# Cross-attention kernel: stacks filled from SBUF, small work moved between steps, triangles after both products, more banks for the last steps

**Profile.** One profiled execution on the slowest core, in us unless ns is written; L12 is line 12 of the kernel. 1 busy time (PEld: TensorE's weight loads), 2 busy tenths in 40 slices (PEclk: granted clock), 3 DMA queues, 4 the chain that ended last, 5 costly groups with the idle time before them and its releaser, 6 DMA issues.

```text
span 480.0 us, 9697 instructions
## 1 busy us (share of the span) xinstructions
PE 391.8 (82%) x3752; PEld 208.2 (43%) x3752; DVE 317.3 (66%) x647; ACT 243.7 (51%) x321; POOL 199.9 (42%) x172
## 2 busy tenths in 40 slices
PE   2803378799999989999999999999999997988750
PEld 1401144355555554545454545454545453543320
DVE  0202186366958995899589958985799589875316
ACT  0500111465566566656665666566656564665641
POOL 8520013315442439243925292529261924053150
PEclk9965595799999999999999999999999997997785
DMA  6579959498638853986297729871888174010002
GB/s 181 139 97 187 197 108 180 128 180 160 117 111 189 158 124 112 212 144 159 94 223 150 160 85 218 158 166 61 231 151 180 44 163 67 4 45 4 1 1 88
DMA packets 33550, 62.13 MB, mean 129 GB/s; under 512 B 4800, under 2 KB 11616, under 8 KB 33504
## 3 DMA queue, kind: packets, MB, share of 16 engines
q1 hardware_dynamic: 31808, 57.05, 55.7%
q0 software_dynamic: 1008, 3.67, 2.2%
q10 hardware_dynamic: 688, 0.79, 0.5%
HBM read 39.19 MB, written 20.99 MB: 125 GB/s over the span
## 4 chain that ended last, share of the span: by engine, by line
PE 42%; DVE 25%; issue 10%; DMA 9%; ACT 5%; POOL 4%; SPq 4%; DVEq 0%; POOLq 0%; ACTq 0%
PE ps_side L782 10%; PE ps_o L866 9%; DVE block_max L641 9%; PE ps_s L818 8%; PE ps_t L843 7%; SPq L294 3%; ACT probs L517 3%; DVE mean L702 3%; DMA scratch_K<-parts_k 2%; DVE squares L700 2%; DMA ctxT_sb<-in_ctxT 2%; PE ps_t L849 2%; PE ps_s L824 2%; PE ps_side L775 2%; PE ps_side L797 2%
## 5 line engine op out<-in xcount | busy, mean ns | idle before, releaser
L641 DVE TENSOR_REDUCE block_max<-ps_s 128x8 f32<-128x1024 f32 x160 | 193.1, 1219 | 99.9 <-PE ps_s L824 99.0
L517 ACT ACTIVATE probs<-ps_t 128x1024 f32<-128x1024 f32 x160 | 163.8, 1023 | 111.1 <-PE ps_t L849 110.9
L818 PE MATMUL ps_s<-stack_K,stack_Q 53*128 53x384 f32 (+3 forms) x512 | 83.1, 384 | 24.5 <-issue 14.2
L843 PE MATMUL ps_t<-stack_Q,stack_K 55*128 55x384 f32 (+3 forms) x512 | 81.4, 376 | 15.5 <-ACT probs L517 11.8
L866 PE MATMUL ps_o<-probs,v_op 128*32 128x512 f32 (+3 forms) x1024 | 93.1, 460 | 0.1
L818 PEld LDWEIGHTS ps_s<-stack_K,stack_Q 53*128 53x128 f32 x512 | 42.3, 192 | 89.8 <-issue 54.4
L466 POOL TENSOR_TENSOR acc<-acc,base 128x256 f32<-128x256 f32 x32 | 23.2, 726 | 93.5 <-DVE acc L684 92.0
L428 POOL TENSOR_TENSOR parts_k<-proj_k,parts_k 128x512 fp32r<-128x512 f32 x14 | 17.9, 1279 | 90.8 <-ACT parts_k L541 90.7
L843 PEld LDWEIGHTS ps_t<-stack_Q,stack_K 55*128 55x128 f32 x512 | 42.8, 195 | 27.5 <-ACT probs L517 22.8
L782 PE MATMUL ps_side<-ctxT_sb,wk_sb 128*128 128x512 f32 x60 | 34.5, 704 | 23.3 <-DMA ctxT_sb<-in_ctxT 13.8
L849 PE MATMUL ps_t<-triangle,select 64*128 64x128 bf16 (+1 forms) x640 | 43.9, 216 | 0.0
(11 more groups left out here) (99 smaller groups left out, 439.0 us busy)
## 6 DMA issues: line engine op xcount, KB each, us to landing
stack_K<-scratch_K SPq DMA_DIRECT2D x96, 128.0 KB, 4.5
stack_Q<-scratch_Q SPq DMA_DIRECT2D x96, 128.0 KB, 4.5
scratch_K<-parts_k SPq DMA_DIRECT2D x16, 512.0 KB, 4.0
scratch_Q<-parts_q SPq DMA_DIRECT2D x16, 512.0 KB, 5.9
ctxT_sb<-in_ctxT SPq DMA_DIRECT2D x8, 512.0 KB, 4.6
x_sb<-in_x SPq DMA_DIRECT2D x8, 512.0 KB, 7.2
xT_sb<-in_xT SPq DMA_DIRECT2D x7, 512.0 KB, 6.7
out<-y POOLq DMA_DIRECT2D x7, 512.0 KB, 3.4
```

Of the source, the lines that this page charges most:

```text
L517: nc.scalar.activation(probs[:, slot:slot + 2, :], ps_t[:], ACT.Exp, scale=SCALE).then_inc(p_ready, 1)
L641: v.tensor_reduce(dst, ps_s[n % 2][:].rearrange("p b (c k) -> p (b c) k", k=P), AX.X, ALU.max)\
L818: mm(banks[:, s, c:c + w], q_s[rows, pair, tile * P:(tile + 1) * P], k_s[rows, pair, 0:w], start=(k == 0), stop=False, skip_group_check=True)
L843: mm(ps_t[:, s, c:c + w], k_s[rows, pair, tile * P:(tile + 1) * P], q_s[rows, pair, S - w:S], start=(k == 0), stop=False, skip_group_check ...
```

**Starting point.**

- time, median of 3: 481.76 us (481.64 to 481.96)
- profiled execution, its time and span: 481.74 us, span 480.0 us
- PE, DVE, ACT, POOL busy: 82%, 66%, 51%, 42%
- PE busy in 20:40, 40:60, 60:80 us: 5.76, 5.32, 15.88 of 20 us
- DMA share, GB/s in 40:60 us: 1.00, 172
- PE and DVE busy in 152:204 us: 49.30 and 42.23 of 52 us
- DMA share, GB/s in 152:204 us: 0.68, 152
- PE and ACT busy in 450:460 us, granted clock: 8.12 and 6.34 of 10 us, 0.67
- L824, triangles of the scores: 43.8 us in 640 matmuls
- stack_K<-scratch_K: 96 transfers of 128 KB, 4.5 us to landing

**Computes.**

```python
Q = relu(x @ Wq.T + bq); K = relu(ctx @ Wk.T + bk); V = relu(ctx @ Wv.T + bv)   # split in 16 heads of 16
scores = einsum('bhqd,bhkd->bhqk', Qh, Kh) / sqrt(16)
scores = where(key_mask == 0, NEG, scores)       # key_mask: the sum of the key's ctx row is not 0
scores = where(causal == 0, NEG, scores)
attn   = softmax(scores) * query_mask[:, None, :, None]
out    = merge_heads(attn @ Vh) + x
return gamma * (out - mean(out)) / (std(out, ddof=1) + 1e-8) + beta
```

**Modification.**

- `stack_half` copies straight from the parts in SBUF to the stack. For that the columns of Wq, Wk, bq and bk are permuted on loading, so that the four heads of a dimension are neighbours, and the three copies of a dimension lie in neighbouring rows: each transfer writes every third row. The scratch tensors and `write_parts` are gone; a parts buffer is free again when its copies have landed.
- The fixed rows of the first stack are issued by ScalarE. The second context and xT are asked for before the second half of the first stack.
- V is taken out of its bank by ScalarE; GpSimd adds its bias. O jobs, the query mask, the steps of the normalisation and the scaling of y move to other steps.
- The triangles (`causal_s`, `causal_t`) come after both products of a step.
- The last 15 transposed steps take turns in three pairs of banks.

```diff
-SIDE = {0: ("VS", 0), 1: ("M", 1), 2: ("K", 0), 4: ("O", 0), 5: ("Q", 0), 7: ("V", 0), 8: ("V", 1), 9: ("O", 1),
-        10: ("V", 2), 11: ("M", 0), 12: ("V", 3), 13: ("O", 2), 14: ("KM", 0), 15: ("K", 1), 17: ("Q", 1), 19: ("O", 3)}
+SIDE = {0: ("VS", 0), 1: ("M", 1), 2: ("K", 0), 4: ("O", 0), 5: ("Q", 0), 7: ("V", 0), 8: ("V", 1), 9: ("V", 2),
+        10: ("O", 1), 11: ("M", 0), 12: ("V", 3), 13: ("O", 2), 14: ("KM", 0), 15: ("K", 1), 17: ("Q", 1), 18: ("O", 3)}
 HIGH = {3: ("K", 0), 6: ("Q", 0), 16: ("K", 1), 18: ("Q", 1)}
 MASK_STEP = 12
-X_STEP = 9
-NORM = {2: 0, 3: 1, 4: 2, 5: 3, 6: 4, 7: 5, 8: 6}
-Y_STEPS = (9, 10, 11, 12)
+X_STEP = 16
+NORM = {2: 0, 3: 1, 5: 2, 6: 3, 7: 4, 8: 5, 11: 6}
+Y_STEPS = (12, 13, 14, 15)
...
             def stack_half(o, b, hf):
                 if b >= 2:
                     sp.wait_ge(t_full, (b - 2) * STEPS + (hf + 1) * STEPS // 2)
-                sp.wait_ge(scratch_in[o], nth(o, b, hf) * 16)
-                for r, part in enumerate(K_PART if o == "K" else Q_PART):
+                sp.wait_ge(high_ready[o], nth(o, b, hf))
+                for r, part in sorted(enumerate(K_PART if o == "K" else Q_PART), key=lambda row: row[1]):
+                    if part == 1:
+                        sp.wait_ge(low_ready[o], nth(o, b, hf))
                     for s in range(2):
-                        sp.dma_start(stack[o][b % 2][s * SUB + r * DH:s * SUB + (r + 1) * DH,
-                                                     hf * 4:hf * 4 + 4, :].bitcast(F32),
-                                     scratch[o][hf * P:(hf + 1) * P, part]
-                                     .rearrange("(i s d) t -> s d i t", s=2, d=DH)[s]).then_inc(stack_in[hf], 16)
+
+                        first = s * SUB + r
+                        sp.dma_start(stack[o][b % 2][first:first + 3 * DH:3, hf * 4:hf * 4 + 4, :].bitcast(F32),
+                                     parts[o][s * SUB:(s + 1) * SUB, part, :].bitcast(F32)).then_inc(stack_in[o][hf], 16)
...
             load_ctx(0)
             load("V", (wv_sb[:, :, 0:D], wvT.rearrange("(c p) n -> p c n", p=P)),
                  (bv_sb[:, 0:D], bv.partition_broadcast(P)))
-            sp.wait_ge(fixed_ready, 2)
-            fix_rows(0)
-            write_parts("K", 0, 0)
-            write_parts("Q", 0, 0)
             stack_half("K", 0, 0)
             stack_half("Q", 0, 0)
             write_mask(0)
             stack_mask(0, 0)
-            write_parts("K", 0, 1)
-            write_parts("Q", 0, 1)
+            load_ctx(1)
+            load_xT(1)
             stack_mask(0, 1)
             stack_half("K", 0, 1)
             stack_half("Q", 0, 1)
-            load_ctx(1)
-            load_xT(1)
             load_x(0)
-            fix_rows(1)
+            fix_rows(sp, 1)
...
             def value_sum(b):
                 pool.wait_ge(read["V"], nth("V", b, NT - 1))
                 pool.wait_ge(mask_ready, 2 * (b + 1))
+                if b >= 1:
+                    steps.done(g.tensor_tensor(v_raw[:, :, 0:D], v_raw[:, :, 0:D],
+                                               bv_sb[:, 0:D].unsqueeze(1).to_broadcast([P, NT, D]), ALU.add))
                 steps.done(g.tensor_scalar(v_raw[:, :, 0:D], v_raw[:, :, 0:D], 0.0, None, ALU.max))
...
+                if b < B:
+                    low("K", b, 1)
+                    values(b)
                 if t >= 2:
                     leave(t - 2)
                 if b < B:
-                    low("K", b, 1)
-                    values(b)
                     low("Q", b, 1)
...
                 if n > 1:
-                    act.wait_ge(scratch_in[o], (n - 1) * 16)
+
+                    act.wait_ge(stack_in[o][1 - hf], n // 2 * STACK_LOADS)
...
+                if kind == "V":
+                    if i == 0:
+                        act.wait_ge(mask_ready, 2 * b)
+                        act.wait_ge(v_op_ready, 2 * b)
+                        act.wait_ge(v_sum_ready, b)
+                    nc.scalar.activation(v_raw[:, i, :], ps_side[:, 0:D + 1], ACT.Copy).then_inc(read[kind], 1)
...
+        def t_banks(b, j):
+
+            n = j - (STEPS - LAG)
+            return (ps_t, ps_s[0], ps_s[1])[n % 3] if b == B - 1 and n > 0 else ps_t
...
+            def scores_t(b, j):
+                n = b * STEPS + j
+                if j % 10 == 0:
+                    pe.wait_ge(max_in[j // 10], (b + 1) * 32)
+                late = j - (STEPS - LAG) if b == B - 1 else 0
+                if n == 0:
+                    pe.wait_ge(read["K"], 2)
+                    pe.wait_ge(read["Q"], 2)
+                elif late in (1, 2):
+                    pe.wait_ge(s_read, B * STEPS)
+                elif late > 2:
+                    pe.wait_ge(p_ready, n - 2)
+                else:
+                    pe.wait_ge(p_ready, n)
+                q_s, k_s, banks = stack["Q"][b % 2], stack["K"][b % 2], t_banks(b, j)
...
+            def causal(banks, columns, side, full):
+
                 for e in range(2):
                     for s in range(2):
                         rows = slice(s * SUB, (s + 1) * SUB)
                         last = mm(diagonals(banks[:, s, :], columns, e), select[rows, e, :],
-                                  triangle[rows, 0, :].unsqueeze(1).to_broadcast([SUB, len(columns), SUB]),
+                                  triangle[rows, side, :].unsqueeze(1).to_broadcast([SUB, len(columns), SUB]),
                                   start=False, stop=(e == 1), skip_group_check=True)
-                last.then_inc(s_full, 1)
-
-            def scores_t(b, j):
-                n = b * STEPS + j
-                if j % 10 == 0:
-                    pe.wait_ge(max_in[j // 10], (b + 1) * 32)
-                if n == 0:
-                    pe.wait_ge(read["K"], 2)
-                    pe.wait_ge(read["Q"], 2)
-                else:
-                    pe.wait_ge(p_ready, n)
-                q_s, k_s = stack["Q"][b % 2], stack["K"][b % 2]
-                pieces = key_pieces(j)
-                for k, (pair, tile, c, w) in enumerate(pieces):
-                    for s in range(2):
-                        rows = slice(s * SUB, s * SUB + T_ROWS)
-                        mm(ps_t[:, s, c:c + w], k_s[rows, pair, tile * P:(tile + 1) * P], q_s[rows, pair, S - w:S],
-                           start=(k == 0), stop=False, skip_group_check=True)
-                columns = [c for _, _, c, _ in pieces]
-                for e in range(2):
-                    for s in range(2):
-                        rows = slice(s * SUB, (s + 1) * SUB)
-                        last = mm(diagonals(ps_t[:, s, :], columns, e), select[rows, e, :],
-                                  triangle[rows, 1, :].unsqueeze(1).to_broadcast([SUB, len(columns), SUB]),
-                                  start=False, stop=(e == 1), skip_group_check=True)
-                last.then_inc(t_full, 1)
+                last.then_inc(full, 1)
+
+            def causal_s(b, m):
+                causal(ps_s[(b * STEPS + m) % 2], [c + w - P for _, _, c, w in query_pieces(m, 0)], 0, s_full)
+
+            def causal_t(b, j):
+                causal(t_banks(b, j), [c for _, _, c, _ in key_pieces(j)], 1, t_full)
...
                     scores_t(b, j)
+                    if t < B:
+                        causal_s(t, m)
+                    if b is not None:
+                        causal_t(b, j)
                         products_after(b, j)
...
+    def by_half(w):
+
+        return np.ascontiguousarray(w.reshape(-1, HALVES, 4, 2, DH).transpose(0, 1, 3, 4, 2).reshape(-1, D))
```

More of the change, by code:

```diff
@@ L37 @@
 S_ROWS, T_ROWS = MAX_ROW, MAX_ROW + PARTS
-STACK_LOADS = 2 * 2 * len(K_PART) * 16
+STACK_LOADS = 2 * len(K_PART) * 16
 NO_KEY = -float(2 ** 100)
@@ L152, in xattn @@
         parts = {"K": sb("parts_k", [P, PARTS, S], F32R), "Q": sb("parts_q", [P, PARTS, S], F32R)}
-        scratch = {o: nc.dram_tensor(f"scratch_{o}", (D, PARTS, S), F32, kind="Internal").ap() for o in "KQ"}
         stack = {o: [sb(f"stack_{o}{i}", [P, PAIRS, S], F32R) for i in range(2)] for o in "KQ"}
@@ L203, in xattn @@
         xT_in = sem("xT_in")
-        x_in = sem("x_in")
+        x_in = [sem(f"x_in{i}") for i in range(2)]
         made = {k: sem(f"made_{k}") for k in PER_BATCH}
@@ L222, in xattn @@
         low_ready = {o: sem(f"low_ready_{o}") for o in "KQ"}
-        scratch_in = {o: sem(f"scratch_in_{o}") for o in "KQ"}
-        stack_in = [sem(f"stack_in{i}") for i in range(2)]
+        stack_in = {o: [sem(f"stack_in_{o}{i}") for i in range(2)] for o in "KQ"}
         query_ready = sem("query_ready")
@@ L257, in transposed, with fix_rows @@
             return (b, j) if 0 <= b < B else (None, j)
+        def fix_rows(eng, i):
+            for s in range(2):
+                for o in "KQ":
+                    rows = fixed[o].shape[0]
+                    first = s * SUB + COARSE
+                    eng.dma_start(stack[o][i][first:first + rows, :, :].bitcast(F32),
```

(55 more changed lines are left out.)

**Forecast.** Transfers bound the kernel to about 96 us, TensorE to 440, then a serial tail of last transposed scores, ScalarE and normalisation. 481.8 - 15 (start) - 3 (rounds), nothing in the tail, gave 463.8 us; predicted 464, range 455 to 473.

**Outcome.** New time over old: 0.9293, so faster.

The changed kernel takes 446.02 us (median, 445.59 to 447.05) against 481.86 us; the ratio is 0.9293 with a 95% interval of 0.9239 to 0.9348. It is faster by 36 us. Of one kernel further down, the one with a single pair of banks to the end, the profiled execution was a slow one (460.37 us, the other three 453.27 to 456.89), so nothing of its profile is used but what lies before its last sequence.

The account below looks back on a forecast made before the run.

Parts of the forecast that it names:

- the counted terms: Start: write gone (about 5 us), 3 MB less queued (18 us, partly hidden), earlier context (about 5.6 us); together 15 us less.
- The earlier request for the next context: Start: asking for the next sequence's context before twelve copies saves about 5.6 us of issue, and less queue stands ahead.
- Rounds, the spreading: Steady stage: spreading small work evenly saves two thirds of TensorE's waits for VectorE's maxima, about 7 us over seven rounds.
- Rounds, the triangles: Steady stage: triangles no longer fill time between an exponential and the next transposed product; TensorE waits some 4 us longer.
- The feared slow kernel: Late triangles hold up nearly every exponential: 0.27 us in each of 160 steps, 43 us, about 506 us; chance of slower 0.05.
- Tail, banks: Tail: more banks may bring the last exponential, at 462.84 us, forward by 3 us; counted as nothing in the sum.
- Tail, the passes over y: Tail: GpSimd's two passes over y and the issue, 6 us, stand ahead of the last residual; net tail gain counted as nothing.

**Why the prediction was wrong.**

It forecast 464 us (455 to 473), as 15 us less at the start, 3 less in the rounds, nothing in the tail. Faster was right; the size was not. Of the 18 us that the sum lacks, 6.2 are at the start (21.2 instead of 15, with a term missing: what a copy costs by the rows it writes), 5.0 in the rounds up to the last sequence (8.0 instead of 3) and 6.9 in the last sequence and the tail, where the sum put nothing. The main cause of the measured gain is how the stacks are filled at the start, 21.2 of 36 us, and it has two halves: writing every third row, and leaving out HBM. With neighbouring rows alone put back the kernel took 459.4 us instead of 446.0 (0.958 of the kernel before, interval 0.952 to 0.963); with the scratch tensor alone put back 458.9 us; with both 469.9, and then the second round began at 97.1 us as before (97.7). Taking away either half alone delays the second round by 13 us (76.5 to 89.7 and 89.4), taking away the second as well by only 7.5 more (to 97.1). Both halves bear on one chain, SyncE's list and the waits in it; why they come to more together than singly was not taken apart.

- **Start, the missing term.** The sum took the copies at the time they had and counted only the bytes that vanish and the order. That the row stride changes the time of a copy was nowhere in it. The copy landed in 2.9 us after the change and 5.2 to 6.4 with neighbouring rows. With all of the change but this row stride the second round began at 89.7 us, 8.0 us earlier than before, where the sum had 15 for just these terms, and the kernel took 459.4 us, inside the range. So the counted terms were set too high by 7 us, the missing one was worth 13, and that the start came out only 6.2 us short is luck. The diff showed this edit, and the queue was at 1.00 of its time with only 172 GB/s in 40:60 us; a full queue at a low rate should have raised the question of what filled it. The Trainium skill's page "SBUF — State Buffer", section "Door 1: The DMA port swizzle", says which rows share one of 16 ports and gives 4 ports to rows 0 to 15 and 8 to rows 0 to 31; by its formula rows 0, 3, ..., 45 reach 8. It states 104 and 189 GB/s for 4 and 8 ports. The trace has about 125 with a full queue on neighbouring rows, and about 200 on every third row with a third of the queue's time free, in copies to both halves of the rows in turn: it agrees in direction, and the 200 is the rate at which SyncE issues (128 KB each 0.64 us), not that of the ports. That the ports are the reason is not shown by a run; the runs compare these two patterns of rows alone.
- **Start, a term that was nothing.** The earlier request for the next context was priced at 5.6 us of issue and some queue time. Put back to its late place, it changed the time from 446.0 to 446.7 us, and with the scratch tensor from 458.9 to 460.5, both inside the spread of single executions. With the scratch tensor and the neighbouring rows put back and the context still early, the second round began at 97.1 us, before at 97.7, which leaves 0.6 us for the place and all else that differs. It had been the longest piece of the chain before (10.21 us), but the maxima's request stands in the same list behind the next sequence's copies and left at 59.8 us with the late place and at 59.7 with the early one.
- **Rounds, the spreading.** Priced at 7 us, from two thirds of VectorE's waits. Right in mechanism, too small: with the small work put back the kernel takes 459.8 us, the rounds 49.13 us instead of 47.26, the eighth begins 9.8 us later, and TensorE waits 9.5 us in 260 for VectorE's maxima instead of 2.6. The timeline of before shows one cluster, the same in each round:

```profile
252.14 1.89 POOL L457 TENSOR_TENSOR base<-v_sum,uniform 128x1024 f32<-128x1024 f32 x1
252.17 1.88 DVE L700 TENSOR_TENSOR squares<-stats 128x4 f32<-128x4 f32 x1
...
254.11 2.36 POOL L460 TENSOR_TENSOR base<-base,x_sb 128x1024 f32<-128x1024 f32 x1
254.16 2.33 DVE L702 TENSOR_SCALAR mean<-mean 128x4 f32<-128x4 f32 x1
...
256.49 1.21 DVE L641 TENSOR_REDUCE block_max<-ps_s 128x8 f32<-128x1024 f32 x1
257.75 0.51 PE L818 MATMUL ps_s<-stack_K,stack_Q 53*128 53x512 f32 x2 [1.08 <-DVE block_max L641]
```

  Two operations on 4 columns, 0.16 and 0.17 us each elsewhere, end with GpSimd's operation beside them, and the row maximum and TensorE wait behind them. In the changed kernel this work stands a step later. A row maximum runs ahead of it (at 275.60 us), the first operation is held only for the end of GpSimd's, the scaling of the mean still for the whole of the next, and TensorE's product at 279.82 does not wait for VectorE:

```profile
275.64 1.89 POOL L451 TENSOR_TENSOR base<-v_sum,uniform 128x1024 f32<-128x1024 f32 x1
276.73 0.82 DVE L700 TENSOR_TENSOR mean<-stats 128x4 f32<-128x4 f32 x1
...
277.61 2.37 POOL L454 TENSOR_TENSOR base<-base,x_sb 128x1024 f32<-128x1024 f32 x1
277.74 2.28 DVE L703 TENSOR_SCALAR mean<-mean 128x4 f32<-128x4 f32 x1
```

  The Trainium skill's page "SBUF — State Buffer", section "Who interferes with whom", says that VectorE's operations with two inputs in SBUF, and its tensor_scalar in a mode that takes two ports, contend with GpSimd's reads for a shared pair of ports, and that the loser waits for the whole instruction. The trace agrees, with 1.88 beside 1.89 and 2.33 beside 2.36 us. The cluster can be only part of the 1.9 us of a round; V's bias, taken from VectorE, is another, and they were not separated.
- **Rounds, the triangles.** Priced at 4 us lost. Beside the new small work they lost nothing: put back behind their own product, they changed the time to 446.9 us and lengthened the rounds from 47.26 to 47.39. The wait for the exponentials did grow, from 2.2 to 12.1 us in 260, but with the triangles put back it was still 10.6, and with the small work put back 5.2: most of it shows only where the waits for VectorE are gone. Beside the old small work the other parts of the change, the triangles among them, do cost something: rounds of 49.13 us against 48.74 before, 2.6 us up to the eighth. That is near the 4 us, but which part costs it was not separated. The feared slow kernel, 0.27 us lost in each of 160 steps and 506 us in all, did not appear: in 260 us TensorE waited 21 times for the exponentials.
- **Tail, banks.** Priced at 3 us, and set off against the passes over y. The stretch of the last 15 exponentials fell from 31.95 to 22.6 us, and one pair of banks put back costs 10 us (456.2 us). The price had no term for TensorE's clock, which was granted at 0.65 to 0.86 in this stretch and is 1.00 after the change: the same 221 matmuls take 17.7 us instead of 25.8, which is 8.0 of the 9.3 us. With one pair of banks put back the clock of the whole kernel was lower too (0.931 to 0.943 against 0.946 to 0.957). The banks are not all of it, as with the old small work the clock fell to 0.50 at the end of the stretch although the banks were there.
- **Tail, the passes over y.** Forecast to take back some 3 us. They took 2.3 us (7.5 against 5.1 us from the last exponential to the last residual); with the small work put back it was 6.0. Whether another place for them would win this back was not tried.

**What to carry to other kernels.**

When a transfer queue is full at a low rate, look at which rows its transfers write before counting bytes: the same bytes to every third row took half the time of the same bytes to 16 neighbouring rows. The longest wait in a chain is worth only what the next list behind it lets through, so two parts that shorten one chain have to be priced together. Where TensorE's granted clock was low in a stretch that the change touches, price the stretch at the full clock too.

**What the runs showed of the hardware.**

- A copy of 128 KB from SBUF to SBUF takes the queue about twice as long on 16 neighbouring rows as on rows three apart (244 against 126 us for the whole queue's work, same packets; the copy lands in 5.2 and 6.4 us against 2.9). With copies out of HBM the difference is smaller: 54.8% of 470.3 us, 258 us, against 41.9% of 459.1, 192 us.
- The issue on SyncE of a copy from 64 source rows took 0.60 us, out of SBUF and out of the scratch tensor alike; that of before, out of the scratch tensor in another order, took 0.43. With the strided rows this, and not the queue, limits the copies to about 200 GB/s.
- TensorE did the same 221 matmuls in 25.8 us at a mean granted clock of 0.73 and in 17.7 us at 1.00.
- Two VectorE operations on 4 columns, 0.16 and 0.17 us elsewhere, took 1.88 and 2.33 us beside GpSimd operations of 1.89 and 2.36 us.
- Open: two rounds of the kernel with scratch tensor and neighbouring rows took 49.96 and 48.07 us where the others took 47.26, and the clock fell to 0.50 at the end of the last sequence with the old small work; neither was followed up.
